# The last batch's expert layer of a two-layer kernel: from pages, scatter and gather to dense pairs of experts summed in PSUM

## The chip, the cores and the metric

The kernel runs on one core of one Trainium2 chip. The metric is device time in microseconds (us). A profiled execution also leaves a trace; its span is the time from the first to the last instruction on the engines: PE (TensorE; PEld is its weight loads), DVE (VectorE), ACT (ScalarE), POOL (GpSimd) and SP (SyncE, which issues DMAs).

## The reference, cut to what matters

Input `x` is 8 batches of 512 tokens of 128 floats. Two layers follow one another, each `x = x + s * silu(f)`, where both `s` (an attention) and `f` (a mixture of experts) read the layer norm of `x`. Layer 1's mixture, which the kernel's names call `1` (the change's title calls it layer 2), has 160 experts of inner width 64:

```
probs = sigmoid(xn @ router.T + bias); top_w, top_idx = top_k(probs, 8)
top_w = 2.5 * top_w / (sum(top_w) + 1e-9)            # combine: 8 of 160 are not zero
h1w    = silu(einsum('th,eih->eti', xn, w_gate)) * combine.T[:, :, None]
routed = einsum('eti,ehi->th', h1w, w_down)
f      = routed + silu(xn @ w_gate_shared.T) @ w_down_shared.T
```

All is float32. Only 8 of 160 experts count for a token, but a dense sum over all 160 with zero weights gives the same numbers.

## The kernel before, in words

**First stage.** All of layer 0 and layer 1's routing, batch by batch. For each batch the router's top 8 of 160 are taken, each (token, expert) is given a row of a page (a page is 128 rows of one expert), and POOL scatters the normalized tokens into those pages in DRAM (`rows`), 32 indirect DMAs a batch. Every expert has one first page of its own; further pages are given out as they are needed, at most 32 new ones a batch. For the last batch numbering starts anew (`restart`): pages 384 to 415 are its further pages and 416 to 575 its first ones, so 576 pages in 144 groups of four. Rows are cleared beforehand by DMAs from `zero`.

**Second stage.** A pipeline over *slots*. Slot `s` of the in-order program of each engine holds, for the group `ORDER[k]`: `turn(s)` (PE: four transposes of the loaded pages into the bank XT; ACT copies to `xT`), `gate(s-1)` (PE into bank HP; ACT silu to `h`), and then for a *fixed* group F (first pages; expert known when the program is written, two experts side by side, 64 columns each) `down_first(s-2)` and ACT's copy to `ys`; for a *dynamic* group d (expert read from a table) `turn_h(s-2)`, ACT's copy to `hT`, `down(s-3)`, ACT's copy to `ys`. SP loads a group of four pages (256 KB) two slots ahead and stores its result (256 KB) to `y_rows`. The order is 40 F, 8 d, then seven times 8 d and 6 F (5 F in the last two): 80 F and 64 d.

**Beside the slots**, at places written out by hand (`plan`), run for each batch `b`: layer 1's attention (`qkv`/`elu`/`exp` on PE and ACT; `mix(b,0)`, `mix(b,2)` and `rms` on DVE; `a_T`, `up`, `down`, `s1`), the shared expert, and the gather. POOL gathers batch `b` as soon as the pages that it can have are stored: four steps of eight indirect DMAs into `y8`, a step being begun when the step before has landed. DVE's `weigh(b,t)` adds the eight gathered rows to the shared expert's sum in PSUM (eight instructions); `end` (ACT silu) and `finish` (DVE) give the output. In the steady part, period `b` (14 slots) holds `mix(b+1,·)`, `rms(b+1)` and `weigh(b,·)`. DVE executes `plan`'s items in program order and so does PE; DVE's `weigh(b,0)` waits for PE's `shared_down`, and ACT's `elu` waits for `mix`.

Lines: `turn` L832, `gate` L853 (F) and L855 (d), `turn_h` L866, `down_first` L876, `down` L886, `a_T` L910, `up` L916, `shared_up` L928, `mix` L1641 to L1672, `rms` L1679 to L1715, `s1` L1721, `weigh` L1733, `finish` L1744 and L1746, gather L1209, layer 0's expert matmuls L782, L788 and L798, its broadcast L772 and its multiplication L1560.

Of the kernel before, what the change touches and what calls it, by code (L numbers as in the profile page):

```python
# [156 lines left out]
RES = {"res_silu", "res_gate", "res_T", "res_add", "res_norm", "res_r1", "xn1_T", "xn1T_copy", "router1", "probs1",  # L157
       "topk1a", "topk1b", "topk1c", "rank", "place_a", "place_b", "place_c", "place_d", "place_e", "place_f", "table", "weights_a", "weights_b", "scatter"}
# [53 lines left out]


def front(b, slot):

    for t in range(T):
        plan(slot + t, ("qkv", b, t), ("elu", b, t))
    plan(slot + T - 1, ("exp", b, 0))
# [6 lines left out]


front(0, 29)
plan(33, ("mix", 0, 0), ("mix", 0, 2), ("rms", 0, 0))
for b, at in ((1, 4), (2, 11)):
    for t in range(T):  # L230
        plan(PERIOD0 + at + t // 2, ("qkv", b, t), ("elu", b, t))
    plan(PERIOD0 + at + 1, ("exp", b, 0))
plan(PERIOD0 + 2, ("shared_up", 0, 0))
plan(PERIOD0 + 3, ("shared_down", 0, 0))
plan(PERIOD0 + 4, ("weigh", 0, 0))
tail(0, PERIOD0 + 6)
plan(PERIOD0 + 7, ("mix", 1, 0), ("weigh", 0, 1))
plan(PERIOD0 + 8, ("mix", 1, 2))
plan(PERIOD0 + 9, ("s1", 0, 0))
plan(PERIOD0 + 10, ("weigh", 0, 2), ("rms", 1, 0))  # L240
plan(PERIOD0 + 14, ("weigh", 0, 3), ("end", 0, 0))
for b in range(1, NB):
    base = BASE[b]
    c = b + LEAD
    more = c < NB
    w0, w1, w2, w3 = (4, 7, 10, 14) if b < NB - 1 else (4, 5, 6, 8)
    tail(b, base + 1)
    plan(base + 2, ("shared_up", b, 0))
    plan(base + 3, ("shared_down", b, 0))
    plan(base + w0, ("weigh", b, 0))  # L250
    plan(base + w0, ("finish", b - 1, 0))
    plan(base + w0, ("s1", b, 0))
    if more:
        plan(base + w0, ("mix", c, 0))
    plan(base + w1, ("weigh", b, 1))
    if more:
        plan(base + w1, ("mix", c, 2))
    plan(base + w2, ("weigh", b, 2))
    if more:
        plan(base + w2, ("rms", c, 0))  # L260
    if c + 1 < NB:
        for t in range(T):
            plan(base + w2 + t // 2, ("qkv", c + 1, t), ("elu", c + 1, t))
        plan(base + w2 + 1, ("exp", c + 1, 0))
    plan(base + w3, ("weigh", b, 3))
    if b < NB - 1:
        plan(base + w3, ("end", b, 0))
# [23 lines left out]
def build(nc, a, out):  # L291
    ctx, first = ExitStack(), ExitStack()
    with ctx:
# [67 lines left out]

        run, runn = sb("run", [P, E1]), sb("runn", [P, E1])
# [10 lines left out]
        xg, xT = keep("xg", [P, RX, Q, D]), keep("xT", [P, 2, Q * P])  # L373
        h, hT = keep("h", [P, 2, Q * P]), keep("hT", [P, 2, Q * P])
# [12 lines left out]
        x1f, og = keep("x1f", [P, T, D]), keep("og", [P, T, D])  # L387

# [18 lines left out]
        loaded = {n: ctx.enter_context(nc.semaphore(f"{n}_loaded")) for n in ("early", "small", "f0", "wg", "wg5", "wg6", "wg7", "wg8", "wg9", "w1", "zeros", "zeros7")}  # L407
        once = {n: ctx.enter_context(nc.semaphore(n)) for n in ("const_ready", "zero_ready", "coef_in", "coef_exp", "neg_ready",
                                                                "tab_ready", "row_ps", "row_ready", "first_done")}
# [6 lines left out]
                 (g2r, "g2r"), (g3r, "g3r"), (lam, "lam"), (before, "before"), (onesb, "onesb"), (jcol, "jcol")]  # L416
# [22 lines left out]
        def _(sp):  # L439
# [26 lines left out]
            def f0(b, units, want, more_x=True):  # L466
# [1365 lines left out]
```

## Time and profile before

| | us |
|---|---|
| three runs | 1365.29, 1368.28, 1372.23 (median 1368.28) |
| the profiled execution: its time | 1373.86 |
| its span, first to last instruction | 1372.1 |
| PE, DVE, ACT, POOL busy in the span | 1157.5, 935.6, 616.2, 554.2 |
| slot 0 of the second stage begins on PE | 798.5 |

The profiled execution is 0.4% above the median of the runs, and 1.76 us of it lie outside its span. Busy time is the time in which an engine had at least one instruction in flight; the first stage is the stretch to about 798 us, the second stage the rest.

### The profile page before, as it was taken

To read this page: it belongs to the slowest core of one execution; us is meant where nothing else is said; L and a number is where in the kernel's file an instruction comes from. 1 tells how busy PE (TensorE), PEld (TensorE's weight loads), DVE (VectorE), ACT (ScalarE), POOL (GpSimd) and SP (SyncE) were. 2 spreads that over 40 slices of the span, in tenths; PEclk is the share of its full clock that TensorE was granted. 3 is DMA by queue.
4 is the path that set the end of the run, shared out by engine and by line. 5 is a ranking of instruction groups with operands and counts; after the bars stand their busy time and mean duration, and the time that the engine had idled before them with its cause. 6 is when DMAs were issued, how large, how long until landed. Compare 5 with 4: busy or idle time off the path is not lost. (4 is left out here: it accounts for less than half of the span.)

```text
span 1372.1 us, 22165 instructions
## 1 busy us (share of the span) xinstructions
PE 1157.5 (84%) x6696; PEld 655.8 (48%) x6696; DVE 935.6 (68%) x2795; ACT 616.2 (45%) x1295; POOL 554.2 (40%) x606
## 2 busy tenths in 40 slices
PE   4999999998998999999989978898698797877620
PEld 2444433433433433434333356697577576666410
DVE  4546867868868768768768646342956968769772
ACT  1424233223233323233222257788667666677510
POOL 0000361350440550531522512425556655656564
PEclk9999999999999999999999999999799998989955
DMA  9952013013012012112149368876475665746512
GB/s 297 298 237 86 24 43 95 24 38 94 31 41 83 33 44 79 38 46 68 38 134 284 111 194 275 248 237 201 139 218 166 197 205 165 235 154 186 168 42 58
DMA packets 155288, 183.59 MB, mean 134 GB/s; under 512 B 16092, under 2 KB 103708, under 8 KB 154548
## 3 DMA queue, kind: packets, MB, share of 16 engines
q1 hardware_dynamic: 138804, 148.82, 33.7%
q0 software_dynamic: 16384, 33.59, 8.8%
q8 instruction: 44, 0.72, 0.2%
q14 instruction: 56, 0.46, 0.1%
HBM read 83.79 MB, written 98.57 MB: 133 GB/s over the span
## 5 line engine op out<-in xcount | busy, mean ns | idle before, releaser
L1209 POOL DMA_INDIRECT y<-y_rows,idxy x256 | 262.9, 1027 | 193.9 <-DMA y<-y_rows,idxy 93.5
L1173 POOL DMA_INDIRECT rows<-xn,idx x256 | 251.4, 982 | 88.3 <-issue 85.0
L1037 ACT ACTIVATE hs<-GY 128x512 f32<-128x512 f32 x176 | 105.0, 597 | 333.4 <-PE GY L782 333.2
L798 PE MATMUL ACC<-hs,wff 128*128 128x512 f32 x352 | 187.5, 622 | 0.0
L782 PE MATMUL GY<-xn0T,wff 128*128 128x512 f32 x352 | 186.1, 610 | 0.0
L1733 DVE SCALAR_TENSOR_TENSOR V<-y,w8all,V 128x128 f32<-128x128 f32 x232 | 82.5, 356 | 116.8 <-PE V L937 68.4
L1153 POOL TENSOR_TENSOR ppause<-neg_half 128x1 f32<-128x1 f32 x64 | 15.0, 234 | 336.5 <-DVE idx L1503 229.6
L832 PE MATMUL U<-ident,xg 128*128 128x128 f32 x576 | 97.1, 294 | 52.1 <-ACT xT L1053 43.1
L1560 DVE TENSOR_TENSOR hs<-hs,B 128x512 f32<-128x512 f32 x96 | 65.7, 685 | 65.8 <-PE B L788 34.9
L832 PEld LDWEIGHTS U<-ident,xg 128*128 128x128 f32 x576 | 68.8, 149 | 77.0 <-issue 56.4
L788 PE MATMUL B<-xw,wff 128*128 128x512 f32 (+2 forms) x304 | 102.4, 611 | 2.1 <-DVE hs L1560 1.6
L782 PEld LDWEIGHTS GY<-xn0T,wff 128*128 128x128 f32 x352 | 62.0, 191 | 80.6 <-issue 79.8
L1354 DVE TENSOR_TENSOR att<-X,causal 128x512 f32<-128x512 f32 x128 | 82.3, 685 | 26.7 <-PE X L664 15.6
L1560 DVE TENSOR_TENSOR hs<-hs,U 128x512 f32<-128x512 f32 x80 | 55.0, 687 | 58.1 <-PE U L788 30.8
L1053 ACT ACTIVATE xT<-U 128x512 f32<-128x512 f32 x144 | 86.2, 598 | 16.2 <-PE U L832 16.1
L1146 POOL TENSOR_TENSOR rs<-rs,neg_half 128x4 f32<-128x4 f32 x16 | 16.4, 1025 | 176.9 <-DVE rs L1247 176.9
L798 PEld LDWEIGHTS ACC<-hs,wff 128*128 128x128 f32 x352 | 56.7, 189 | 63.2 <-issue 31.8
L1519 DVE SCALAR_TENSOR_TENSOR terms<-pp,p 128x160 f32<-128x160 f32 x256 | 83.7, 382 | 0.8
L788 PE MATMUL U<-xw,wff 128*32 128x512 f32 (+2 forms) x272 | 82.9, 601 | 0.0
L855 PE MATMUL B<-wff,xT 128*128 x512 | 75.2, 294 | 7.6 <-ACT h L1062 6.4
L1062 ACT ACTIVATE h<-B 128x256 f32<-128x256 f32 (+1 forms) x144 | 69.7, 484 | 16.5 <-PE B L855 15.0
L855 PEld LDWEIGHTS B<-wff,xT 128*128 128x128 f32 x512 | 68.0, 207 | 11.6 <-issue 11.4
(276 smaller groups left out, 2076.8 us busy)
## 6 DMA issues: line engine op xcount, KB each, us to landing
xg<-rows SPq DMA_DIRECT2D x144, 256.0 KB
y_rows<-ys SPq DMA_DIRECT2D x144, 256.0 KB
rows<-zero SPq DMA_DIRECT2D x2, 12288.0 KB, 47.0
rows<-zero SPq DMA_DIRECT2D x6, 2048.0 KB, 9.5
wd<-in_wd SPq DMA_DIRECT2D x1, 5120.0 KB, 24.8
wff<-in_w SPq DMA_DIRECT2D x3, 1408.0 KB, 9.1
rows<-xn,idx POOLq DMA_INDIRECT x256
y<-y_rows,idxy POOLq DMA_INDIRECT x256
```

Of the source, the lines that this page charges most:

```text
L782: nc.tensor.matmul(G[u % 2][:, :], w1_0[:, u * P:(u + 1) * P], xn0T[:], start=True, stop=True).then_inc(sem["g_ps"], 1)
L788: last = nc.tensor.matmul((U, B)[k % 2][p0:p1, :], w3_0[:, u * P + p0:u * P + p1], xw[:, e % 2, :], start=True, stop=True)
L798: nc.tensor.matmul(ACC[:, :], w2_0[:, v, :], hs[:, v % RH, :], start=(v == 0), stop=(v == U0 - 1))\
L832: last = nc.tensor.transpose(XT[:, q * P:(q + 1) * P], xg[:, k % RX, q, :], ident[:])
L855: last = nc.tensor.matmul(HP[:, q * P:(q + 1) * P], x, wgz[:, bass.ds(at[q], 2 * INTER)], start=True, stop=True)
L1037: nc.scalar.activation(hs[:, u % RH, :], G[u % 2][:, :], ACT.Silu).then_inc(sem["silu_ready"], 1)
L1053: nc.scalar.activation(xT[:, n % 2, :], XT[:, :], ACT.Copy).then_inc(two["xt_ready"], 1)
L1173: pool.indirect_dma_start(rows, bass.IndirectOffsetOnAxis(ap=idx[:, t * 8 + k:t * 8 + k + 1], axis=0), xn1[:, t, :], None)\
L1209: pool.indirect_dma_start(y8[:, i % RG, k, :], None, y_d[0:groups * Q * P, :], bass.IndirectOffsetOnAxis(ap=idxy[:, b, t * 8 + k:t * 8 + k ...
L1519: link(nc.vector.scalar_tensor_tensor(terms[:, k % TERMS, :], place[:, t, :], p8[:, t, k:k + 1], pr[:, t, :], ALU.is_equal, ALU.mult, accu ...
L1560: nc.vector.tensor_tensor(hs[:, u % RH, :], hs[:, u % RH, :], (U, B)[ITEM_UP[u] % 2][:, :], ALU.mult)\
L1733: ins = nc.vector.scalar_tensor_tensor(o, y[:, k, :], w, o, ALU.mult, ALU.add)
```

## The change

Batch 7 (the last) no longer has pages. `restart`, its rank, its places, its scatter, the clearing of its pages, its gather and its four `weigh` are gone, and so are 40 F and 8 d groups: 40 F and 56 d groups are left. In place of them come 40 *dense* slots D (double pairs, `DENSE_SLOT`), each with two pairs of experts (`i` = 0, 1) over all 512 tokens of batch 7. A pair takes on PE `all_gate` (two matmuls of 64 columns side by side, 512 moving columns, float32, from `x7T`, which is loaded once), `all_weight` (two bfloat16 matmuls that spread the pair's combine weights over 64 partitions each, from `cw7T`, in three bfloat16 parts) and `all_down` (one 128 by 128 by 512 float32 matmul that accumulates into bank DP over all 80 pairs). ACT does the silu from PSUM (`copy_x` and `silu`), DVE multiplies it with the spread weights (`weight(k,0)`, `weight(k,1)`: 128 by 512, one operand in PSUM). In slot `s` PE runs `all_down(s-3,0)`, `all_gate(s,0)`, `all_weight(s-3,1)`, `all_gate(s-1,1)`, `all_weight(s-2,0)`, `all_down(s-4,1)`; DVE runs `weight(s-3,1)` and `weight(s-2,0)` ahead of the items that `plan` puts into the slot. The combine weights are made once (`cw7`, `cw7_T`, `cw7T_copy`) in the first slots.

The order becomes 40 F, 6 D (the front), 8 d, then six times 8 d with 4, 4, 5, 5, 5, 5 D behind them, and 6 D at the end: 136 slots. `START[b]`, called q below, is 54, 66, 78, 91, 104, 117, 130; period `b` runs q to the next START: 8 d from q to q+7, then the D. `plan` is written anew: `mix(c,0)` with c = b+1 at q+2, `mix(c,2)` at q+5, `weigh(b,0)` at q+7, `rms(c)` at q+8, `weigh(b,1)` at q+9, `weigh(b,2)` at q+11, `weigh(b,3)` at the next q. Batch 0's attention moves ahead (slots 20 to 24 instead of 29 to 33). `xT` and `h` have three buffers instead of two; `down` has one PSUM bank (YP) instead of two. Batch 7's output is made by `shared7_up`, `shared7_down`, `end7`, `turn7`, `finish7`.

```
-LAST_DYNAMIC = E1 + (NB - 1) * MORE_PAGES
-LAST_STATIC = LAST_DYNAMIC + MORE_PAGES
-NJ = LAST_STATIC + E1
+NS = NB - 1
+NJ = E1 + NS * MORE_PAGES
 NG = NJ // Q
...
+NU = E1 // 2
+TE = E1 // 4
+KC = 3 * TE
+RH1 = 3
...
+END_STEPS = {0: ["res_gate"], 1: ["res_add"], 2: ["res_norm"], 3: ["res_r1"], 4: ["probs1"], 5: ["topk1a"], 6: ["topk1b"], 7: ["topk1c"], 8: ["cw7"]}
...
+FRONT_UNITS = 6
+BESIDE = (4, 4, 5, 5, 5, 5)
+DENSE_SLOT = -1
+ORDER = list(range(SG)) + [DENSE_SLOT] * FRONT_UNITS + list(range(SG, GATHER0))
+FOR_GATHER, START = [GATHER0], [len(ORDER)]
+for b in range(NS - 1):
     ORDER += range(GATHER0 + GSTEP * b, GATHER0 + GSTEP * (b + 1))
...
+    FOR_GATHER.append(GATHER0 + GSTEP * (b + 1))
+    ORDER += [DENSE_SLOT] * BESIDE[b]
+    START.append(len(ORDER))
+ORDER += [DENSE_SLOT] * (NU // 2 - ORDER.count(DENSE_SLOT))
+NK = len(ORDER)
...
+SEAM = {-1: ["res_T"], 1: ["xn1_T"], 2: ["xn1T_copy"], 3: ["router1"], 4: ["probs1"], 11: ["cw7_T"], 12: ["cw7T_copy"], 14: ["table_row"]}
...
+    plan(20 + t, ("qkv", 0, t), ("elu", 0, t))
+plan(23, ("exp", 0, 0))
+plan(24, ("mix", 0, 0), ("mix", 0, 2), ("rms", 0, 0))
+for t in range(T):
+    plan(SG + t // 2, ("qkv", 1, t), ("elu", 1, t))
+plan(SG + 2, ("exp", 1, 0))
+for b in range(NS):
+    q, c, last = START[b], b + 1, b == NS - 1
+    if b:
+        plan(q, ("weigh", b - 1, 3))
+        plan(q + 2, ("end", b - 1, 0))
+    tail(b, q)
+    plan(q + 2, ("mix", c, 0))
+    plan(q + 3, ("shared_up", b, 0))
+    plan(q + 7 if last else q + 4, ("shared_down", b, 0))
+    plan(q + 4, ("s1", b, 0))
+    if b:
+        plan(q + 5, ("finish", b - 1, 0))
+    if not last:
+        plan(q + 5, ("mix", c, 2))
+        plan(q + 7, ("weigh", b, 0))
+        plan(q + 8, ("rms", c, 0))
+        plan(q + 9, ("weigh", b, 1))
+        plan(q + 11, ("weigh", b, 2))
+        if c + 1 < NB:
+            for t in range(T):
+                plan(q + 8 + t // 2, ("qkv", c + 1, t), ("elu", c + 1, t))
+            plan(q + 10, ("exp", c + 1, 0))
+q, b = START[NS - 1], NS - 1
+plan(q + 6, ("mix", b + 1, 2))
+plan(q + 8, ("weigh", b, 0))
+plan(q + 9, ("rms", b + 1, 0), ("weigh", b, 1))
+tail(b + 1, q + 10)
+plan(q + 12, ("s1", b + 1, 0), ("weigh", b, 2), ("shared7_up", b + 1, 0))
+plan(q + 13, ("shared7_down", b + 1, 0), ("end7", b + 1, 0), ("turn7", b + 1, 0), ("finish7", b + 1, 0))
+plan(q + 14, ("end", b, 0), ("finish", b, 0), ("weigh", b, 3))
+plan(q + 15, ("end", b, 1), ("end", b, 2), ("finish", b, 1), ("finish", b, 2))
...
-        xg, xT = keep("xg", [P, RX, Q, D]), keep("xT", [P, 2, Q * P])
-        h, hT = keep("h", [P, 2, Q * P]), keep("hT", [P, 2, Q * P])
+        xg, xT = keep("xg", [P, RX, Q, D]), keep("xT", [P, RH1, Q * P])
+        h, hT = keep("h", [P, RH1, Q * P]), keep("hT", [P, 2, Q * P])
...
+        gy = ctx.enter_context(nc.psum_tensor("GY", [P, 3, 512], F32))
+        ACC, G = gy[:, 0, :], [gy[:, 1, :], gy[:, 2, :]]
...
-                        clear(rows, LAST_DYNAMIC, NJ - LAST_DYNAMIC, "zeros7")
...
+                n = PAGE_NO[k]
+                if n >= RX:
+                    sp.wait_ge(two["xt_ps"], PAGED[n - RX] + 1)
+                sp.dma_start(xg[:, n % RX, :, :], rows_v[ORDER[k]]).then_inc(two[f"xg{n % RX}"], 16)
...
+            def s_cw7_T(t):
+
+                pe.wait_ge(once["cw7_in"], 1)
...
+                last.then_inc(once["cw7_ps"], 1)
...
+            def all_gate(k, i):
+                p = pair(k, i)
+                bank = (XT, HP)[i]
+                if i == 0:
+                    if DENSE_NO[k] == 0:
+                        pe.wait_ge(loaded["x7"], 16)
+                    pe.wait_ge(two["xt_ready"], k)
+                else:
+                    pe.wait_ge(two["h_ready"], k)
+                for e in range(2):
+                    at = (p * 3 + e * 2) * INTER
+                    last = nc.tensor.matmul(bank[e * INTER:(e + 1) * INTER, :], wgz[:, at:at + INTER], x7T[:], start=True, stop=True)
+                last.then_inc(two[("xt_ps", "gt_ps")[i]], 1)
+
+            def all_weight(k, i):
+                p = pair(k, i)
+                j, at = 2 * p // TE, 2 * p % TE
+                if i == 0:
+                    pe.wait_ge(two["y_ready"], FIXED_END[k])
+                    if TURNED[k]:
+                        pe.wait_ge(two["ht_ready"], TURNED[k])
+                else:
+                    pe.wait_ge(two["y_ready"], k)
+                for e in range(2):
+                    last = nc.tensor.matmul((HTP, YP)[i][e * INTER:(e + 1) * INTER, :], sel7[:, at + e:at + e + 1].broadcast_to([KC, INTER]),
+                                            cw7T[j // 2][0:KC, j % 2 * L:(j % 2 + 1) * L], start=True, stop=True)
+                last.then_inc(two[("ht_ps", "y_ps")[i]], 1)
+
+            def all_down(k, i):
+                p = pair(k, i)
+                if i == 0:
+                    pe.wait_ge(two["ht_ready"], TURNED[k] + 1)
+                else:
+                    pe.wait_ge(two["y_ready"], k + 1)
+                nc.tensor.matmul(DP[:, :], wd_1[:, p * D:(p + 1) * D], (xT, h)[i][:, k % RH1, :], start=(p == 0), stop=False)\
+                    .then_inc(two[("dense_x_done", "dense_h_done")[i]], 1)
...
+            def d_shared7_up(b, t):
+                pe.wait_ge(two["xsh_loaded"], 16 * (b + 1))
+                pe.wait_ge(two["gl_ready"], b + 1)
+                nc.tensor.matmul(A1[0:INTER, :], wgs[:], xsh[:], start=True, stop=True).then_inc(two["sg_ps"], 1)
+
+            def d_shared7_down(b, t):
+                pe.wait_ge(two["sg_ready"], b + 1)
+                nc.tensor.matmul(DP[:, :], wds[:], sg[0:INTER, :], start=False, stop=True).then_inc(two["sh_ps"], 1)
+
+            def d_turn7(b, t):
+                pe.wait_ge(two["g7_ready"], 1)
+                pe.wait_ge(two["s1_ready"], b + 1)
+                for t in range(T):
+                    last = nc.tensor.transpose(A0[:, t * P:(t + 1) * P], g7T[:, t * P:(t + 1) * P], ident[:])
+                last.then_inc(two["o7_ps"], 1)
...
+                if 0 <= s - 3 < NK and DENSE[s - 3]:
+                    all_down(s - 3, 0)
+                if s < NK:
+                    all_gate(s, 0) if DENSE[s] else turn(s)
+                if 0 <= s - 3 < NK and DENSE[s - 3]:
+                    all_weight(s - 3, 1)
+                if 0 <= s - 1 < NK:
+                    all_gate(s - 1, 1) if DENSE[s - 1] else gate(s - 1)
+                if 0 <= s - 2 < NK and not FIXED[s - 2]:
+                    all_weight(s - 2, 0) if DENSE[s - 2] else turn_h(s - 2)
+                if 0 <= s - 4 < NK and DENSE[s - 4]:
+                    all_down(s - 4, 1)
+                if 0 <= s - 3 < NK and s - 3 in DYNAMIC:
                     down(s - 3)
-                if 0 <= s - 2 < NG and FIXED[s - 2]:
+                if 0 <= s - 2 < NK and FIXED[s - 2]:
...
+            def x_free(k):
+                if k >= RH1 and DENSE[k - RH1]:
+                    act.wait_ge(two["dense_x_done"], DENSE_NO[k - RH1] + 1)
+                elif k >= RH1:
+                    act.wait_ge(two["gt_ps"], k - RH1 + 1)
+
...
+            def copy_x(k):
+                act.wait_ge(two["xt_ps"], k + 1)
+                x_free(k)
+                nc.scalar.activation(xT[:, k % RH1, :], XT[:, :], ACT.Silu if DENSE[k] else ACT.Copy).then_inc(two["xt_ready"], 1)
...
+            def s_cw7(t):
+
+                join()
+                for t in range(T):
+                    link(nc.vector.scalar_tensor_tensor(place[:, t, :], pr[:, t, :], s8[:, t:t + 1], chosen[:, t, :], ALU.mult, ALU.mult))
...
+                nc.vector.tensor_tensor(cwp7[:, :, :, 2, :], rest, cwp7[:, :, :, 1, :], ALU.subtract).then_inc(once["cw7_in"], 1)
...
+            def weight(k, i):
+                dve.wait_ge(two[("xt_ready", "h_ready")[i]], k + 1)
+                dve.wait_ge(two[("ht_ps", "y_ps")[i]], (TURNED[k], k)[i] + 1)
+                o = (xT, h)[i][:, k % RH1, :]
+                nc.vector.tensor_tensor(o, o, (HTP, YP)[i][:, :], ALU.mult).then_inc(two[("ht_ready", "y_ready")[i]], 1)
+
             steps2 = {n[2:]: f for n, f in locals().items() if n.startswith("d_")}
             for s in range(LAST_SLOT):
+                if 0 <= s - 3 < NK and DENSE[s - 3]:
+                    weight(s - 3, 1)
+                if 0 <= s - 2 < NK and DENSE[s - 2]:
+                    weight(s - 2, 0)
```

## Rows read from the trace of the kernel before

**Rows 1.** Stages: window, length; busy PE, PEld, DVE, ACT, POOL; clock, DMA share, GB/s.

```profile
820.00:880.00 60.00, 52.73 (x553) 38.58 (x552) 23.93 (x115) 45.57 (x93) 20.39 (x25) 1.00 0.87 272
...
1014.00:1069.00 55.00, 45.09 (x344) 37.79 (x344) 42.09 (x84) 38.59 (x72) 31.84 (x32) 0.91 0.63 191
...
1310.00:1372.00 62.00, 8.10 (x24) 4.25 (x24) 28.11 (x81) 5.84 (x10) 34.64 (x36) 0.53 0.20 52
```

**Rows 2.** Groups by line: POOL's gathers; busy, mean ns, idle before, its releasers.

```profile
L1209 POOL DMA_INDIRECT y<-y_rows,idxy x256 | 262.9, 1027 | 193.9 <-DMA y<-y_rows,idxy 93.5 <-issue 71.1 <-DMA y_rows<-ys 21.1
```

**Rows 3.** Timeline of POOL: the first gather and the last (start, length).

```profile
928.41 0.98 POOL L1209 DMA_INDIRECT y<-y_rows,idxy  x1 [21.11 <-DMA y_rows<-ys]
...
1363.19 0.94 POOL L1209 DMA_INDIRECT y<-y_rows,idxy  x1 [0.30 <-issue]
```

**Rows 4.** Timeline of DVE: one period, and mix(7,0) at the end.

```profile
1013.84 1.22 DVE L1641 SCALAR_TENSOR_TENSOR pos<-neg,pos 128x1024 f32<-128x1024 f32 x1
...
1024.58 3.10 DVE L1733 SCALAR_TENSOR_TENSOR V<-y,w8all,V 128x128 f32<-128x128 f32 x8
1027.58 2.35 DVE L1647 TENSOR_TENSOR prod<-pos,v 128x1024 f32<-128x1024 f32 x2
...
1037.11 3.10 DVE L1733 SCALAR_TENSOR_TENSOR V<-y,w8all,V 128x128 f32<-128x128 f32 x8
1040.11 0.68 DVE L1679 TENSOR_TENSOR sq<-at 128x512 f32<-128x512 f32 x1
...
1049.51 3.09 DVE L1733 SCALAR_TENSOR_TENSOR V<-y,w8all,V 128x128 f32<-128x128 f32 x8
1063.72 3.10 DVE L1733 SCALAR_TENSOR_TENSOR V<-y,w8all,V 128x128 f32<-128x128 f32 x8 [11.11 <-PE V L937]
...
1068.65 1.22 DVE L1641 SCALAR_TENSOR_TENSOR pos<-neg,pos 128x1024 f32<-128x1024 f32 x1
...
1285.46 1.26 DVE L1641 SCALAR_TENSOR_TENSOR pos<-neg,pos 128x1024 f32<-128x1024 f32 x1
```

**Rows 5.** Timeline of PE in the second stage: first d, a stall, a whole slot.

```profile
897.34 1.15 PE L855 MATMUL B<-wff,xT 128*128 x8 [0.41 <-issue]
...
1040.00 0.63 PE L832 MATMUL U<-ident,xg 128*128 128x128 f32 x4 [4.15 <-ACT xT L1053]
1042.00 2.07 PE L855 MATMUL B<-wff,xT 128*128 x8 [1.37 <-ACT h L1062]
...
1049.71 0.60 PE L832 MATMUL U<-ident,xg 128*128 128x128 f32 x4
1050.14 1.06 PE L855 MATMUL B<-wff,xT 128*128 x8
...
1052.37 0.60 PE L910 MATMUL X<-ident,a1b 128*128 128x128 f32 x4
```

**Rows 6.** Timeline of PE in layer 0: matmuls shaped like those of a D.

```profile
304.18 2.74 PE L798 MATMUL ACC<-hs,wff 128*128 128x512 f32 x6
307.52 0.38 PE L772 MATMUL U<-cw0T,sel 24*128 24x512 bf16 x1 [0.60 <-DVE xn0T L1546]
307.83 1.12 PE L782 MATMUL GY<-xn0T,wff 128*128 128x512 f32 x2
...
768.99 1.08 PE L788 MATMUL B<-xw,wff 128*64 128x512 f32 x4
...
770.00 0.33 PE L658 MATMUL X<-ident,qk 128*128 128x128 f32 x1
```

**Rows 7.** Groups by line: a multiplication from PSUM, ACT's functions and their table loads.

```profile
L1560 DVE TENSOR_TENSOR hs<-hs,B 128x512 f32<-128x512 f32 x96 | 65.7, 685 | 65.8 <-PE B L788 34.9 <-ACT hs L1037 29.3 <-issue 1.3
...
L1053 ACT ACTIVATE xT<-U 128x512 f32<-128x512 f32 x144 | 86.2, 598 | 16.2 <-PE U L832 16.1
...
L1102 ACT ACT_TABLE_LOAD x8 | 10.3, 1283 | 0.1
```

**Rows 8.** DMA issues: an output store; KB, us to landing.

```profile
out_dram<-og SPq DMA_DIRECT2D x1, 128.0 KB, 2.3
```

More of the change, by code:

```diff
@@ new lines @@
+ORDER += [DENSE_SLOT] * (NU // 2 - ORDER.count(DENSE_SLOT))
+NK = len(ORDER)
+LAST_SLOT = START[NS - 1] + 18
+DENSE = [g == DENSE_SLOT for g in ORDER]
+FIXED = [0 <= g < SG for g in ORDER]
+PAGED = [k for k in range(NK) if not DENSE[k]]
+DYNAMIC = [k for k in range(NK) if not DENSE[k] and not FIXED[k]]
+PAGE_NO = [k - sum(DENSE[:k]) for k in range(NK + 1)]
+DENSE_NO = [sum(DENSE[:k]) for k in range(NK + 1)]
+TURNED = [k - sum(FIXED[:k]) for k in range(NK + 1)]
+DYN_NO = [k - sum(FIXED[:k]) - sum(DENSE[:k]) for k in range(NK + 1)]
@@ L195 @@
+FIXED_END = [max([f + 1 for f in range(k) if FIXED[f]], default=0) for k in range(NK + 1)]
 WG_PARTS = 5
-SEAM = {-1: ["res_T"], 1: ["xn1_T"], 2: ["xn1T_copy"], 3: ["router1"], 4: ["probs1"], 7: ["rank"], 26: ["table_row"]}
-STORE_X1, STORE_XN1, FIRST_INPUTS = 2, 4, 25
+SEAM = {-1: ["res_T"], 1: ["xn1_T"], 2: ["xn1T_copy"], 3: ["router1"], 4: ["probs1"], 11: ["cw7_T"], 12: ["cw7T_copy"], 14: ["table_row"]}
+STORE_X1, STORE_XN1, FIRST_INPUTS = 2, 4, 14
 AFTER = {}
 def ends(b, part):
-    return (0, T, b + 1) if b < NB - 1 else (*ENDS[part], NB + part)
+    return (0, T, b + 1) if b < NS - 1 else (*ENDS[part], NS + part)
@@ L209, in plan @@
 def plan(slot, *items):
     AFTER.setdefault(slot, []).extend(items)
[L214 to L218, printed above, removed]
 def tail(b, slot):
@@ L224, in tail @@
         plan(slot + i, (name, b, 0))
[L227 to L267, printed above, removed]
@@ L560, in _ @@
                     load_wg(8)
-                if s + 2 < NG:
+                if s + 2 < NK and not DENSE[s + 2]:
                     load_rows(s + 2)
-                if 0 <= s - 4 < NG:
+                if 0 <= s - 4 < NK and not DENSE[s - 4]:
                     store_y(s - 4)
@@ L831, in turn @@
                 for q in range(Q):
-                    last = nc.tensor.transpose(XT[:, q * P:(q + 1) * P], xg[:, k % RX, q, :], ident[:])
+                    last = nc.tensor.transpose(XT[:, q * P:(q + 1) * P], xg[:, n % RX, q, :], ident[:])
                 last.then_inc(two["xt_ps"], 1)
             def gate(k):
-                if k == SG:
+                if DYN_NO[k] == 0 and not FIXED[k]:
                     pe.wait_ge(once["row_ready"], 1)
@@ L1604, in _ @@
             for u in range(4 * U0):
-                for name, t in beside(LAST_STEPS, u, {"res"}):
-                    if name == "place_a":
-                        restart()
+                for name, t in beside(END_STEPS, u, {"res"}):
                     if name in steps:
```

227 lines of the change are left out of this document (118 added, 109 removed).

## The prediction

> **What bounds the kernel now.** I read the stages first, then POOL, then DVE and PE side by side over one period. Layer 0 is left as it is (slot 0 begins at 798.5 us), so everything is decided in the second stage. The stages [rows 1] show its three parts: the first 40 F run with the DMA engines 87% busy; in the steady part no engine is full (PE 45.1 and DVE 42.1 of 55 us, the clock 0.91); the last 62 us hold 8 us of PE and are gathering. The gathers are one chain: 256 of them in 32 steps, their own time 262.9 and 193.9 us of idle before them, of which 21.1 come before the first [rows 2], so 435.7 us or 13.6 a step, from 928.4 to the end [rows 3]. But they do not set the pace of the steady part. That is a loop through two in-order programs [rows 4]: `mix` starts at 1013.84 and at 1068.65, a period of 54.8, in which DVE works without a gap from 1013.84 to 1052.6 and then waits 11.11 us for `shared_down`, because PE, which had itself stood 4.15 us behind ACT, comes to that place late [rows 5]. `mix(7,0)` starts at 1285.46; the two last batches' gathers then end the kernel 86.6 us later.
>
> **What it removes.** Of the 32 gather steps the last four (4 x 13.6 = 54 us, bare at the end), and the last scatter, which runs beside the first F and costs the path little. 40 F and 8 d fall away on PE. A d slot is 2.66 us at full clock (1049.71 to 1052.37) [rows 5]. For an F slot I have only a bound: 553 matmul records at 24 a slot are 23 slots in 60 us, 2.6 each, with 52.7 of PE for them and what stands between them [rows 1], 2.3 each; I take 2.0.
>
> **What a D costs.** Its matmuls have near relatives in layer 0 [rows 6]. A product: three took 2.74, so 0.91; single ones 0.95. A gate, two halves of 64 columns side by side: 1.01 to the next instruction (768.99 to 770.00), so the halves share the time. A spread: the bfloat16 broadcast with 512 columns gives way after 0.31 (307.52 to 307.83); two halves beside each other cost between 0.21 (less its start-up) and 0.62 (one after the other); I take 0.3, as the float32 halves do overlap. Two pairs: 2 x (0.93 + 0.97 + 0.3) = 4.4 us, bounds 4.0 and 5.0. The Trainium skill (TensorEngine Tiling (Array Packing), Key Properties) says that changing the tiling mode, not merely the tile, drains the engine; a D changes between 64 and 128 columns twice. The 1.01 of the split gate against 0.91 of the full product [rows 6] agrees with a drain of about a tenth; charging it for both changes would make a D 4.6 by the page and the whole some 6 us longer. DVE gets two multiplications of 0.69 [rows 7] per D, about 0.65 apart; ACT two silus of 0.6 [rows 7], beside PE.
>
> On PE alone the trade is a loss: 40 x 4.4 = 176 us come, 40 x 2.0 + 8 x 2.66 = 101 go, so 75 more, against the 54 bare ones at the end.
>
> **The front.** The first d gate was at 897.3 [rows 5], the first gather at 928.4 [rows 3]: 31 us for nine slots, copy and store. Now six D (26.4) come before the first d, and batch 1's `qkv` and batch 0's `a_T` and `up` among its slots (about 4, estimate); the absent scatter gives back some of the DMA waits (0 to 10; I take 2, as the F still load and store the same pages). `cw7_T` and its copy stand where the rank's matmuls stood: nothing. First gather: 928.4 + 28.4 = 957 (950 to 963). DVE's order puts `weigh(0,·)` ahead of period 0's multiplications, so these and `mix(2,0)` behind them wait for all four steps: 4 x 13.2 (a little under 13.6, as D move no pages) = 53, then `weigh` 3.1 and a last product, spread and multiplication, 4: `mix(2,0)` at 1017, about as before (1013.84).
>
> **The period.** Here lies the cost. Between `mix(c,0)` and the first multiplication of the period's D, DVE's order has `mix(c,0)` 10.7, `s1` and `finish` 1.9 (with a `weigh`, 4.93 from 1063.72 to 1068.65), `mix(c,2)` 9.5, `weigh` 3.0, `rms` 9.4, `weigh` 3.0 [rows 4]: 37.6 us. It waits for no one in them. PE needs about 33 to come to the same place (8 d 21.3, batch work 6 to 7, five gates and spreads of the first D 5): it stands 4 to 5 us. Then `mix(c+1,0)` stands at q'+2 (q' the next START), behind the last multiplication, and that needs PE. From the first multiplication to the last PE issues five D, 22.0, less 5.1 issued before and 1.8 that come after, plus three turns and a gate 2.2 (0.44 and 0.9 each [rows 5]), `a_T` and `up` 1.5, and 1.8 for the two multiplications at the ends and hand-overs: 20.6; with four D 16.2. `weigh(b,2)` and `weigh(b,3)` fit into DVE's pauses there. So a period is 37.6 + 20.6 = 58.2, or 53.8. The clock adds to it: behind the 4.15 us of standing the eight gate matmuls took 2.07 instead of 1.06 [rows 5], the granted clock of that stage being 0.91 [rows 1], so part of it at the lower level of 1.2 GHz; from 1042.0 to 1047.3 PE did 2.6 us of work less. The same standing, with a D's products behind it, costs 2.6 a period (0 if the stand is short, 5 if all of a D falls in it): 60.8 and 56.4. From `mix(2,0)` to `mix(7,0)` there is one period with four D and four with five: 56.4 + 4 x 60.8 = 300 (before 271.6 from 1013.84 to 1285.46). `mix(7,0)`: 1317. Gathers need 53 a period and have 56 to 61, so they drop out.
>
> **The end.** From `mix(7,0)`: 10.7; three D slots in step with DVE 16 (clock included); `mix(7,2)` 9.5; last pair 3.4; `weigh` 3.0; `rms` 9.4; then one chain at the lower clock: `a_T`, copy, `up`, table load 1.28 [rows 7] and gelu, `down` 7.7; shared expert, again a table load, sum, silu, turn 7.9; `finish7` 1.3, `finish` 0.7, the last `weigh` 3.1, silu and `finish` 1.8, store 2.3 [rows 8]: 76.8. Span 1317 + 77 = 1394; with the 1.76 outside, 1395.8; the runs' median stands 0.4% under the profiled execution, so **1390 us**, 1.6% slower.
>
> **Rivals.** (a) *The last gathers are gained and the loop hides the D* (faster): PE's own work sets the period, 8 x 2.66 + 22.0 + 9.2 (45.1 [rows 1] less 21.3, 12 for six F and 2.6 of slow clock) = 52.5, or 48.1. Then 1017 + 48.1 + 4 x 52.5 + 77 = 1352, as time 1348. For it: no engine is full, and DVE's total is only 49. Against it: DVE's run and the D's multiplications stand in one in-order program, one behind the other. It decides from a mean period of 54.2 on (271 over five, a time of 1361); mine is 60. (b) *Nothing to measure*: the clock stays up, and a D costs between 4.0 and 4.4. At 4.4: periods 53.8 and 58.2, end 74, span 1017 + 287 + 74 = 1378. At 4.0 (twenty instead of 22.0, and 4.7, 1.7 for what lies outside): periods 52.7 and 56.7, the front 2.4 shorter, 1015 + 280 + 74 = 1369. As time 1365 to 1374. (c) *The spreads don't overlap and a D is 5.0*: per period 2.6, front 4, end 2: 19 more, 1409. (d) That the change leaves the gather in is excluded: POOL's loop ends at batch 6.
>
> **How the numbers follow.** A measurement of this kernel can tell about 0.5% from no change (1361.4 to 1375.1). Forecast (1376 to 1400) 0.47, (c) and beyond 0.16, (b) 0.17, (a) 0.20. Faster 0.20, same 0.17, slower 0.63. The range leaves out the lower half of (a) and what lies beyond (c): 1354 to 1412; the forecast's own is 1376 to 1400.
>
> **What would show it.** Right: the first gather near 957; L1641's `mix(c,0)` starts 56 to 61 apart and `mix(7,0)` near 1317; once a period PE idle 3 to 6 us, released by DVE's write of `xT`, and a lower clock behind it; POOL waiting for stores or DVE between batches; no gather in the last 40 us. Wrong: starts 54 apart or less (PE never waits for the multiplication); a gate pair well off 1.0 or a spread off 0.3; a first gather before 945; a chain at the end much shorter than 77.

## The result and the profile after

The changed kernel takes 1395.33 us (median of 8 runs, 1391.99 to 1398.71), the kernel before 1371.97 (8 runs, 1365.29 to 1373.01): a ratio of 1.0179, 95% interval 1.0158 to 1.0199. It is 1.8% slower, where 1390 us and 1.6% slower had been forecast. The profiled execution spans 1394.0 us against 1372.1.

The gathers first: the group of POOL's gathers (busy, mean ns, idle before and its releaser), to be held against [rows 2], and the first one in the timeline, against [rows 3].

```profile
L1320 POOL DMA_INDIRECT y<-y_rows,idxy x224 | 229.5, 1025 | 308.3 <-DMA y_rows<-ys 186.5
...
960.66 1.03 POOL L1320 DMA_INDIRECT y<-y_rows,idxy  x1 [155.56 <-DMA y_rows<-ys]
...
1341.98 0.94 POOL L1320 DMA_INDIRECT y<-y_rows,idxy  x1 [0.30 <-issue]
```

224 gathers are left of 256; the first is 32 us later than before, and the last is issued 52 us ahead of the end. Their idle time is 308.3 us instead of 193.9, but 155.56 of it lie ahead of the first gather, where 21.11 did before: behind the first it is 152.7 instead of 172.8. The rest of the 186.5 us for stores, 30.9 in three waits, is new; before, POOL waited for a store only ahead of its first gather. So POOL now waits for stores between batches, and with the last gather 52 us ahead of the end the chain that ended the kernel before is off the path.

DVE over one period, as in [rows 4] (start, length, operation, idle time before it and its releaser); `mix(4,0)`, `mix(5,0)` and `mix(7,0)` start at L1759.

```profile
1134.21 1.22 DVE L1759 SCALAR_TENSOR_TENSOR pos<-neg,pos 128x1024 f32<-128x1024 f32 x1
...
1156.37 3.10 DVE L1851 SCALAR_TENSOR_TENSOR V<-y,w8all,V 128x128 f32<-128x128 f32 x8
1159.37 0.68 DVE L1797 TENSOR_TENSOR sq<-at 128x512 f32<-128x512 f32 x1
...
1168.79 3.09 DVE L1851 SCALAR_TENSOR_TENSOR V<-y,w8all,V 128x128 f32<-128x128 f32 x8
1171.79 0.68 DVE L1879 TENSOR_TENSOR xT<-xT,GY 128x512 f32<-128x512 f32 x1
1177.04 0.69 DVE L1879 TENSOR_TENSOR h<-h,GY 128x512 f32<-128x512 f32 x1 [4.57 <-PE GY L941]
...
1194.91 0.69 DVE L1879 TENSOR_TENSOR h<-h,GY 128x512 f32<-128x512 f32 x1 [2.86 <-PE GY L941]
1195.51 1.22 DVE L1759 SCALAR_TENSOR_TENSOR pos<-neg,pos 128x1024 f32<-128x1024 f32 x1
...
1320.37 1.22 DVE L1759 SCALAR_TENSOR_TENSOR pos<-neg,pos 128x1024 f32<-128x1024 f32 x1
```

No bracket stands between 1134.21 and 1171.79: for 37.6 us DVE waits for nobody, and the first multiplication of the period's double pairs (L1879, `xT`) is the last thing in that run. From there on six of the nine multiplications left wait for a spread of PE (L941), the other three come straight behind a `weigh` or another multiplication, and `mix(5,0)` starts 23.7 us later. PE in the same place (L911 is a d's `down`, L951 a product, L927 a gate, L941 a spread):

```profile
1165.84 1.16 PE L911 MATMUL GY<-wd,hT 128*128 x8
1172.52 2.07 PE L951 MATMUL GY<-xT,wd 128*128 128x512 f32 x2 [5.53 <-DVE xT L1879]
1174.53 1.98 PE L927 MATMUL U<-x7T,wff 128*64 128x512 f32 x4
1176.29 0.64 PE L941 MATMUL GY<-xn,sel 120*64 120x512 bf16 x2
1176.71 1.65 PE L927 MATMUL B<-x7T,wff 128*64 128x512 f32 x4
1178.20 0.38 PE L941 MATMUL GY<-wff,sel 120*64 120x512 bf16 x2
1179.44 1.12 PE L951 MATMUL GY<-xT,wd 128*128 128x512 f32 x2 [0.86 <-DVE xT L1879]
1180.49 1.08 PE L927 MATMUL U<-x7T,wff 128*64 128x512 f32 x4
```

PE stands 5.53 us for DVE's `xT`. The product behind it takes 2.07 instead of 1.12, the next gate 1.98 instead of 1.08 and the one after 1.65. The granted clock falls to 0.50 within the stand, at about 1171, and reads so until about 1177.5: the lower of the clock's two levels (1.2 instead of 2.4 GHz), for some 5 us of PE's work, of which half, 2.5 us, is lost (an estimate from these rows). The windows from one `mix` to the next and the end (length; busy PE, PEld, DVE, ACT, POOL; granted clock, DMA share, GB/s) answer to [rows 1]:

```profile
1017.12:1072.91 55.79, 49.18 (x294) 32.29 (x293) 46.73 (x92) 34.76 (x61) 35.36 (x35) 0.97 0.45 135
1134.21:1195.51 61.30, 54.03 (x307) 33.30 (x306) 48.38 (x94) 35.95 (x63) 34.15 (x34) 0.94 0.41 122
1256.88:1320.37 63.49, 56.24 (x304) 31.94 (x303) 49.05 (x96) 37.35 (x64) 32.70 (x32) 0.95 0.30 92
1320.37:1394.00 73.63, 39.43 (x117) 13.91 (x115) 52.87 (x104) 11.59 (x20) 15.16 (x15) 0.74 0.12 36
```

The books close. `mix(2,0)` starts 3.3 us later than before (1017.1), the five periods up to `mix(7,0)` take 303.3 instead of 271.6 (31.7 more), and from there to the end it is 73.6 instead of 86.6 (13.0 less): 22.0 in all, and the spans are 21.9 apart.

### The profile page after: what moved, and what is told of

It reads as the page before. It is cut to its first block and busy times, and to the rows that moved or that the text cites. A ratio compares the mean times of both kernels' runs of the same rounds, so it can differ in the third digit from the quotient of the medians.

```text
span 1394.0 us, 20953 instructions
## 1 busy us (share of the span) xinstructions
PE 1235.4 (89%) x6344; PEld 620.9 (45%) x6344; DVE 957.0 (69%) x2741; ACT 590.5 (42%) x1225; POOL 484.2 (35%) x534
## 5 line engine op out<-in xcount | busy, mean ns | idle before, releaser
L1320 POOL DMA_INDIRECT y<-y_rows,idxy x224 | 229.5, 1025 | 308.3 <-DMA y_rows<-ys 186.5
L1285 POOL DMA_INDIRECT rows<-xn,idx x224 | 218.2, 974 | 74.8 <-issue 72.6
L821 PE MATMUL GY<-hs,wff 128*128 128x512 f32 x352 | 187.5, 622 | 0.0
L1165 ACT ACTIVATE h<-B 128x512 f32<-128x512 f32 (+1 forms) x136 | 72.8, 535 | 78.9 <-PE GY L951 60.2
L951 PE MATMUL GY<-xT,wd 128*128 128x512 f32 x80 | 51.5, 729 | 58.6 <-DVE xT L1879 58.6
L1679 DVE TENSOR_TENSOR hs<-hs,U 128x512 f32<-128x512 f32 x80 | 55.0, 687 | 57.7 <-PE U L811 30.5
L821 PEld LDWEIGHTS GY<-hs,wff 128*128 128x128 f32 x352 | 56.7, 189 | 63.4 <-issue 31.0
L1879 DVE TENSOR_TENSOR h<-h,GY 128x512 f32<-128x512 f32 x40 | 27.4, 685 | 76.5 <-PE GY L941 76.5
L1638 DVE SCALAR_TENSOR_TENSOR terms<-pp,p 128x160 f32<-128x160 f32 x224 | 73.1, 382 | 0.5
L856 PE MATMUL U<-ident,xg 128*128 128x128 f32 x384 | 62.2, 286 | 8.3 <-ACT xT L1159 6.0
L879 PE MATMUL B<-wff,xT 128*128 x448 | 62.2, 282 | 5.3 <-ACT h L1165 5.3
```

Source lines behind the costliest of these rows:

```text
L821: nc.tensor.matmul(ACC[:, :], w2_0[:, v, :], hs[:, v % RH, :], start=(v == 0), stop=(v == U0 - 1))\
L856: last = nc.tensor.transpose(XT[:, q * P:(q + 1) * P], xg[:, n % RX, q, :], ident[:])
L951: nc.tensor.matmul(DP[:, :], wd_1[:, p * D:(p + 1) * D], (xT, h)[i][:, k % RH1, :], start=(p == 0), stop=False)\
L1285: pool.indirect_dma_start(rows, bass.IndirectOffsetOnAxis(ap=idx[:, t * 8 + k:t * 8 + k + 1], axis=0), xn1[:, t, :], None)\
L1320: pool.indirect_dma_start(y8[:, i % RG, k, :], None, y_d[0:groups * Q * P, :], bass.IndirectOffsetOnAxis(ap=idxy[:, b, t * 8 + k:t * 8 + k ...
L1679: nc.vector.tensor_tensor(hs[:, u % RH, :], hs[:, u % RH, :], (U, B)[ITEM_UP[u] % 2][:, :], ALU.mult)\
```

## The experiments

Theory A is that of the prediction: a period is DVE's in-order run up to the first multiplication, then a stretch that PE paces, and the clock that PE loses by standing. Rival B: PE's own work sets the period, and its standing costs nothing. Rival C: the gathers and their stores do. Where an edit is a diff against the version of an earlier experiment, it says so. Each ratio is to the kernel before, run beside that version; its medians there lay between 1369.4 and 1374.1 us, so a difference of a few us between two versions' times may not be theirs.

**1. rms in three parts.** DVE's work is the same; two of the three parts move behind the first multiplications.

```diff
-        plan(q + 8, ("rms", c, 0))
-        plan(q + 9, ("weigh", b, 1))
-        plan(q + 11, ("weigh", b, 2))
+        plan(q + 8, ("weigh", b, 1))
+        plan(q + 9, ("rms", c, 1))
+        plan(q + 10, ("rms", c, 2))
+        plan(q + 11, ("rms", c, 3))
+        plan(q + 12, ("weigh", b, 2))
...
```

The lines left out cut rms's own code into three functions.

> Theory A (DVE's in-order run of 37.6 us from mix(c,0) to the first multiplication, then a stretch paced by PE, set the period): nothing is left out, but rms's 9.4 us is cut into 3.4, 3.5 and 2.5 us; only the first part stays ahead of the first multiplication, the other two stand behind it, in pauses in which DVE waited for PE. The run is 31.5 us, PE reaches the same place after some 33, so the stand of 5.5 us vanishes and the slow clock behind it: periods 53 to 55 instead of 61.3, mix(7,0) near 1288 instead of 1320, time 1360 to 1370. Rival B (PE's own work sets the period, the stand costs nothing): periods stay at 61, time 1392 to 1398. Rival C (the gathers and their stores set the period): the same, 1392 to 1398.

Measured: 1357.31 us, ratio to the kernel before 0.9906 (0.9877 to 0.9935). `mix(7,0)` starts at 1284.1, the full periods are 53.1 to 53.2 us and the last 55.4. DVE and PE around the first multiplications (L1895, L953), and one period's window:

```profile
1153.76 0.23 DVE L1818 TENSOR_TENSOR sh<-sh,inv 128x64 f32<-128x64 f32 x1
1154.24 0.69 DVE L1895 TENSOR_TENSOR xT<-xT,GY 128x512 f32<-128x512 f32 x1 [0.26 <-PE GY L943]
...
1158.78 0.68 DVE L1895 TENSOR_TENSOR xT<-xT,GY 128x512 f32<-128x512 f32 x1
```

```profile
1155.06 1.05 PE L953 MATMUL GY<-xT,wd 128*128 128x512 f32 x2
...
1159.52 1.13 PE L953 MATMUL GY<-xT,wd 128*128 128x512 f32 x2 [1.10 <-DVE xT L1895]
```

```profile
1122.35:1175.59 53.24, 51.17 (x307) 32.64 (x306) 47.95 (x95) 35.85 (x63) 33.08 (x32) 1.00 0.44 139
```

Here it is DVE that waits, 0.26 us; PE comes to its product without a stand and is kept 1.10 once behind the second part of rms. The clock is 1.00, and PE is busy 51.2 of 53.2 us. B and C fall as accounts of the changed kernel: the work and the gathers are unchanged, and 37.5 of the 303.3 us of five periods are gone. What is left is a period set by PE's own work.

**2. rms whole, one multiplication later.**

```diff
-        plan(q + 8, ("rms", c, 0))
         plan(q + 9, ("weigh", b, 1))
+        plan(q + 10, ("rms", c, 0))
```

> Nothing is left out; rms moves whole, one multiplication later, so DVE's total and PE's order are unchanged. Theory A: the first multiplication comes 9.4 us earlier (PE no longer stands there), but the second waits behind rms; PE stands there 2 to 3 us instead of 5.5 at the first. Periods 57 to 59, time 1377 to 1386. Were it DVE's total that counts and not its order, or under B and C: 1392 to 1398.

Measured: 1396.55, ratio 1.02 (1.0163 to 1.0236), and full periods of 61.4 to 61.6, so no gain over the changed kernel: my numbers for A failed. DVE and PE:

```profile
1166.92 0.69 DVE L1879 TENSOR_TENSOR xT<-xT,GY 128x512 f32<-128x512 f32 x1 [3.56 <-PE GY L941]
...
1177.13 0.68 DVE L1879 TENSOR_TENSOR h<-h,GY 128x512 f32<-128x512 f32 x1
1177.72 0.68 DVE L1879 TENSOR_TENSOR xT<-xT,GY 128x512 f32<-128x512 f32 x1
```

```profile
1170.71 0.39 PE L941 MATMUL GY<-wff,sel 120*64 120x512 bf16 x2
1178.46 2.07 PE L951 MATMUL GY<-xT,wd 128*128 128x512 f32 x2 [7.36 <-DVE xT L1879]
```

I had left out that DVE, now early, has to wait 3.56 us for PE's first spread, and can't begin rms meanwhile: it stands in order behind the multiplication. So the second `xT` multiplication is done 43.3 us after `mix` (1135.12 to 1178.4), PE has only 3.4 us of work in between (1167.74 to 1171.1), and it stands 7.36 instead of 5.53, with the same slow products behind. That B and C also expected 1392 to 1398 makes this run no evidence between them; what it shows, with run 1, is that the room between two multiplications takes 3.3 us (1.10 of standing) and not 9.4.

**3. PE kept busy in its stand.** Ahead of the first product of each of five periods:

```diff
+FILL = 5
...
+                if s - 11 in START[1:NS - 1]:
+                    pe.wait_ge(two["y_ready"], s - 3)
+                    for _ in range(FILL):
+                        nc.tensor.matmul(YP[:, :], x7T[:, 0:P], x7T[:], start=True, stop=True)
```

> Five products of 512 columns with no reader (4.6 us) are added on PE once in each of five periods, in the place where it stands 5.5 us; nothing is left out. Theory A with the clock term: the stand is filled, the clock stays at its upper level behind it, and a period is 1.3 to 2.6 us shorter: time 1382 to 1389. If the lower clock cost nothing on the path: 1395. If the fill itself were on the path (rival B, PE's own work sets the period): 4.6 more a period, 1415 to 1420.

Measured: 1380.66, ratio 1.0096 (1.0065 to 1.0128), 14.7 us less than the changed kernel (11 by the two ratios), for more work. PE, and a period's window:

```profile
1160.25 4.56 PE L1027 MATMUL GY<-x7T 128*128 128x512 f32 x10 [0.69 <-ACT ys L1188]
1165.24 1.13 PE L952 MATMUL GY<-xT,wd 128*128 128x512 f32 x2 [0.43 <-DVE xT L1884]
1166.29 1.08 PE L928 MATMUL U<-x7T,wff 128*64 128x512 f32 x4
```

```profile
1126.78:1185.60 58.82, 55.97 (x317) 34.50 (x316) 48.54 (x95) 35.95 (x63) 35.75 (x35) 1.00 0.42 128
```

The product behind the fill takes 1.13 and the gate 1.08, the clock is 1.00, and full periods are 58.6 to 58.8 instead of 61.3: the stand's clock loss is 2.6 us a period, the predicted size. Over the five periods it is 12.1 us in the two profiles; the rest of what lies between them comes ahead of these periods and behind them (this one's first gather is at 956.8), where the edit changes nothing. The Trainium skill (TensorE: Matmul & The Clock Gate, The HAM clock gate) says that the slow clock is the default and activity lifts it; the traces agree, as the granted clock falls to 0.50 in the changed kernel's stand and five products that nobody reads keep it at 1.00.

**4. Half of a d's `down`.** Leaves out two of the four pages' products of each d slot.

```diff
-                for q in range(Q):
+                for q in range(Q // 2):
                     last = nc.tensor.matmul(YP[:, q * P:(q + 1) * P], hT[:, n % 2, q * P:(q + 1) * P],
```

> Leaves out half of every d slot's down matmuls (two of the four pages' products are not computed): some 0.45 us less PE work in each of eight d slots of a period, 3.6 a period, all of it ahead of the first multiplication. Theory A: PE only stands longer, by as much (about 9 us instead of 5.5); the periods stay at 61 and the time at 1390 to 1397 (the front's eight d give back up to 3 us). Rival B (PE's own work sets the period): 3.6 less a period and the front's share, 1372 to 1378. Rival C: 1392 to 1398.

Measured: 1393.31, ratio 1.0185 (1.0147 to 1.0223). PE at the first product of a period, and the window:

```profile
1229.48 2.08 PE L951 MATMUL GY<-xT,wd 128*128 128x512 f32 x2 [9.09 <-DVE xT L1879]
```

```profile
1191.18:1252.63 61.45, 50.63 (x275) 29.71 (x274) 48.37 (x94) 35.08 (x63) 32.22 (x34) 0.92 0.39 121
```

PE does 3.4 us less in a period, stands 9.09 instead of 5.53 us, and the period stays at 61.4. That speaks against B.

**5. One weigh later, rms left in its place.**

```diff
-        plan(q + 9, ("weigh", b, 1))
+        plan(q + 10, ("weigh", b, 1))
```

> Nothing is left out; against the changed kernel only the second weigh (3.0 us of DVE) moves behind the first multiplication, rms stays whole and ahead of it. Theory A (what counts is the length of DVE's run up to the first multiplication against PE's 32.8 us up to the same place, whatever stands in the run): the run is 34.6 instead of 37.6, PE's stand 2.5 instead of 5.5, periods 55.7 (no clock loss left) to 58.3 (all of it left) instead of 61.3, time 1367 to 1380. Rival (it was rms itself, its chain of small dependent operations, that hurt in its place): 1393 to 1398.

Measured: 1370.59, ratio 0.9992 (0.9974 to 1.0009): 25 us less than the changed kernel from moving 3.0 us of DVE's work a period. PE behind the runs of the three full periods:

```profile
1101.69 1.12 PE L951 MATMUL GY<-xT,wd 128*128 128x512 f32 x2 [2.45 <-DVE xT L1879]
1102.74 1.08 PE L927 MATMUL U<-x7T,wff 128*64 128x512 f32 x4
...
1157.69 1.70 PE L951 MATMUL GY<-xT,wd 128*128 128x512 f32 x2 [2.87 <-DVE xT L1879]
1159.32 1.98 PE L927 MATMUL U<-x7T,wff 128*64 128x512 f32 x4
...
1215.11 1.12 PE L951 MATMUL GY<-xT,wd 128*128 128x512 f32 x2 [2.63 <-DVE xT L1879]
1216.16 1.97 PE L927 MATMUL U<-x7T,wff 128*64 128x512 f32 x4
```

DVE's run is 34.5 to 34.9 us there (34.6 expected), and the stand 2.45 to 2.87 us instead of 5.53. Behind the one of 2.45 nothing is slow, the clock of that period is 1.00, and it lasts 55.6, the end expected without a clock loss (55.7); in the other two (clock 0.97) a product or a gate is slow, and they last 57.4 and 57.7, below the other end (58.3). So it is the length of the run that counts, not what stands in it.

**6. The front.** Run 1's version, and three D of the front moved into period 0, whose multiplications stand between batch 0's weighs.

```diff
-FRONT_UNITS = 6
-BESIDE = (4, 4, 5, 5, 5, 5)
+FRONT_UNITS = 3
+BESIDE = (7, 4, 5, 5, 5, 5)
...
+        else:
+            plan(q + 8, ("rms", c, 0))
+            plan(q + 9, ("weigh", b, 0))
+            plan(q + 10, ("weigh", b, 1))
+            plan(q + 13, ("weigh", b, 2))
```

> The version with rms in three parts, and besides it three of the six double pairs of the front moved into period 0, where PE stands 13 us while DVE waits for batch 0's gathers; DVE's multiplications there stand between the weighs. Nothing is left out. Theory A (a double pair of the front delays the first gather by 4.3, and four gather steps of 11 to 13 us lead from it to mix(2,0), with 13 us of PE free): first gather 947 to 949 instead of 961, mix(2,0) 1004 to 1008 instead of 1018, everything behind it alike, time 1343 to 1348 (1357 without it). Rival (period 0 is set by PE's work, so that a double pair costs the same in either place): mix(2,0) at 1018, time 1355 to 1360.

Measured: 1344.19, ratio 0.979 (0.9765 to 0.9814). The first gather is at 946.2, `mix(2,0)` at 999.8, 18.6 us ahead of run 1's; 4 us more than expected. Run 1's stretch up to `mix(2,0)`, and this run's:

```profile
945.00:1018.36 73.36, 58.71 (x364) 40.52 (x364) 34.91 (x78) 43.52 (x76) 37.95 (x39) 0.88 0.39 127
```

```profile
930.00:999.79 69.79, 68.15 (x420) 44.10 (x419) 39.30 (x84) 47.27 (x83) 35.76 (x37) 1.00 0.43 132
```

The 13 us counted are run 1's two stands (8.40 and 5.07). What the expectation left out is the slow work behind both: the products there take 2.07 and 2.08, and with what follows them some 3.8 us are lost (an estimate from the records). Here the clock of the stretch is 1.00 instead of 0.88, and that loss is gone as well.

**7. The end.** Run 1's version with `mix(7,·)` in four parts and rms in three, one to a D, and `weigh(6,0)` behind rms.

```diff
+    if last:
+        plan(q + 2, ("mix_a", c, 0))
+        plan(q + 3, ("mix_b", c, 0))
+        plan(q + 4, ("mix_a", c, 2))
...
-plan(q + 6, ("mix", b + 1, 2))
-plan(q + 8, ("weigh", b, 0))
-plan(q + 9, ("rms", b + 1, 0), ("weigh", b, 1))
-tail(b + 1, q + 10)
+plan(q + 5, ("mix_b", b + 1, 2))
+plan(q + 6, ("rms", b + 1, 1))
+plan(q + 7, ("rms", b + 1, 2))
+plan(q + 8, ("rms", b + 1, 3))
+plan(q + 9, ("weigh", b, 0), ("weigh", b, 1))
+tail(b + 1, q + 9)
```

> The version with rms in three parts, and besides it the end rearranged: mix(7,0) and mix(7,2) in two parts each, one part to a double pair, rms(7) in three parts behind them, weigh(6,0) behind rms. Nothing is left out. Theory A (from mix(7,0) on the end is DVE's in-order work and its waits for PE, of which there are 11 us of 73, and one weigh that stands ahead of rms): the end is 59 to 64 us instead of 73, time 1343 to 1349. Rival (the end is set by the last batch's gathers, which would land no earlier than 1325, with four weighs and the store behind them): 1354 to 1360.

Measured: 1344.85, ratio 0.979 (0.9762 to 0.9819). Run 1's end, from its `mix(7,0)` on, and the `mix(7,0)` of this run, whose span is 1343.4:

```profile
1284.14:1357.40 73.26, 38.76 (x117) 13.81 (x115) 52.88 (x104) 11.59 (x20) 20.81 (x21) 0.73 0.14 42
```

```profile
1285.58 1.22 DVE L1772 SCALAR_TENSOR_TENSOR pos<-neg,pos 128x1024 f32<-128x1024 f32 x1
```

From there to the end it is 57.8 us instead of 73.3, a little under the 59 to 64 expected. The gathers don't hold the end.

**8. Both.** Runs 6 and 7 together.

> The version with rms in three parts, and both of the other edits: three double pairs moved from the front into period 0, and the end rearranged. Theory A: the two gains lie in different stretches and add up, time 1330 to 1337. Rival (the gathers take over once either is done, as their chain of 28 steps begins near 948 and its last weighs come behind it): 1343 to 1350.

Measured: 1330.49, ratio 0.9695 (0.9675 to 0.9715): the gains add up, and this version is faster than both kernels, than the changed one by 64.8 us. Two of its windows, a full period and the end:

```profile
1160.67:1213.78 53.11, 51.16 (x307) 32.62 (x306) 48.10 (x94) 35.86 (x63) 33.91 (x33) 1.00 0.46 140
...
1269.21:1327.10 57.89, 37.70 (x117) 13.28 (x115) 52.02 (x104) 11.70 (x20) 25.87 (x24) 0.81 0.20 55
```

In the period PE is busy 96% of the time at full clock; at the end DVE is, 90%.

**9. The kernel before with rms in parts.** The same split, one slot apart, without any D.

```diff
-        plan(base + w2, ("rms", c, 0))
+        for i in (1, 2, 3):
+            plan(base + w2 + i - 1, ("rms", c, i))
```

> The kernel before (no double pairs), with rms cut into the same three parts, one slot apart; nothing is left out. Theory A (rms hurt only because multiplications on which PE waits stood behind it on DVE; the kernel before has none, and its DVE waits 11 us a period for PE anyway): no gain, 1364 to 1378. Rival (rms whole is a hindrance in any arrangement, so that the gain of the version with parts says nothing of the change): the kernel before gains as well, 1330 to 1355.

Measured: 1369.98, ratio 0.9998 (0.9983 to 1.0013). The split is worth nothing without the multiplications that stand behind rms, so run 1's gain is not one that the kernel before could have had by the split. No other work of DVE falls between the three parts there (rms runs from 1041.1 to 1050.6 without a gap), so the run tests the split and not another place for rms; whether the kernel before would gain by another order on DVE is not shown.

## Why the prediction was right

- **The front.** The first gather came at 960.7 for 957 (950 to 963): 4 us late, behind the six D. Up to the first d gate the front was 27.2 longer (924.6 for 897.3), and from there to the first gather 5.0 (36.1 instead of 31.1): 32.2 where I had 26.4 for the six D, 4 for the batch work and less 2. Six D of 4.28 are 25.7, so the rest came to 6.5 for 2, of which batch 1's `qkv` alone is 3.0 (897.55 to 899.03 and 901.55 to 903.03). `mix(2,0)` came at 1017.1 for 1017 all the same, because the way there from the first gather took 56.5 for 60: four steps of some 12.2 (960.66 to 1009.30), not 13.2. Two misses cancel there, and that `mix(2,0)` is exact is luck.
- **A D.** 4.28 us in the front, from gate to gate, for 4.4 (the lines below). The two halves of a gate share their time, and so do the two halves of a spread, which gives way to a gate after 0.22 and to a product after 0.31. The Trainium skill's drain (TensorEngine Tiling (Array Packing), Key Properties) would have made it 4.6, by the estimate of a tenth for each change; the measurement decides, 4.28. A difference that agrees with such a drain is there: a gate gives way to a gate after 0.91 (903.03 to 903.94), to a d's 128-column gate after 1.01 (1142.62 to 1143.63 in run 1). That it is a drain is not shown.

```profile
911.38 1.08 PE L927 MATMUL U<-x7T,wff 128*64 128x512 f32 x4
...
915.66 1.08 PE L927 MATMUL U<-x7T,wff 128*64 128x512 f32 x4
```

- **The period.** The run is 37.6 us, as predicted to a tenth, PE's stand 5.5 for 4 to 5, the stretch with its clock loss 23.7 for 23.2; full periods 61.3 for 60.8, the one with four D 55.8 for 56.4. Runs 1, 4 and 5 show that the run is what binds, run 3 the 2.6 of the clock. The last period was mis-sized: 63.5 for 60.8; it is also the longest in run 1 (55.4 for 53.1), where PE stands 1.3 us at most, so 2.3 of it are PE's (busy 53.3 instead of 51.2): what follows those five D is not d turns and a d gate but gates and spreads of the next D. `mix(7,0)`: 1320.4 for 1317.
- **The end.** 73.6 for 77. The term that was too long is the shared expert's: 7.9 us reckoned, 4.4 measured (from the end of `s1` at 1381.2 to `finish7` at 1385.6). Of these 3.5, 1.3 are ACT's second table load, which begins at 1378.3, while PE still does `down`, and 0.9 are PE's `shared_up`, which begins at 1380.4, beside `s1`; the other 1.3 have no row of their own. The last pair went the other way, 4.7 for 3.4 (1356.66 to 1361.36), behind a stand of 6.86. So 3.4 too little ahead of the end and 3.4 too much in it cancel; the span of 1394 is exact by that luck.
- **The time.** The profiled execution took 1395.8, as summed up. The runs' median is 1395.33, 0.03% under it and not the 0.4% taken over from the kernel before; that step makes the whole of the difference between 1390 and 1395.
- **The F slots.** The bound for them was misread: an F slot holds 20 matmul records and not 24 (`turn` 4, `gate` 8, `down_first` 8), so the 553 records are 27.7 slots at most and 1.9 of PE each, with what stands between them; at full clock one takes 1.8 (821.01 to 822.78 in the kernel before). The 2.0 taken is close by luck, and with 1.8 rival (a) would have had 53.7 instead of 52.5.
- **The rivals.** (a), PE's own work as the bound at 52.5 a period, is what run 1 made of it (53.1): the price was near, the condition (DVE's multiplications not behind its run) was not met. (b) wanted the clock to stay up; run 3 shows that this alone gives 1381, still slower. (c) falls with the measured D.

## What to carry to other kernels

When work is given to an engine that has slack in total, look at where it stands in that engine's in-order program: a short operation behind 37 us of other work made PE wait once a period, and 25 to 38 us came back by moving 3 to 6 us of that work behind it. Cut long pieces to the room that the other engine's work leaves between two hand-overs (here about 3 us), and check where the early engine would itself have to wait. A stand of the matmul engine can be paid twice, by itself and by the slow clock behind it: here 5.5 us of standing cost 2.6 more a period, while nothing was slow behind stands up to 1.6.

## What was not expected of the hardware

- In run 5, stands of nearly one length came out differently: behind 2.45 us a product took 1.12 and the gate 1.08, behind 2.87 us 1.70 and 1.98; behind 2.63 the gate took 1.97, and in the last period behind 2.67 it took 1.08. Behind the 2.63 the granted clock was still 1.00 while the product ran and fell to 0.50 at about 1216.1, 1.0 us after PE had begun to work again; behind the 2.87 it fell about 0.4 us after. In the periods of the changed kernel and of run 1, stands of 0.85 to 1.58 slowed nothing behind them. So a stand of some 2.5 us has no single price.
- Five products (4.56 us) on PE that nobody reads, once in each of five periods, made these periods 12.1 us shorter in all.
